# Norms on VectorE, one GpSimd step per rotated tile, filler matmuls and new order tables in a two-layer kernel

## The chip, the cores and the metric

The kernel runs on one core of one Trainium2 chip. The metric is the device time of one execution in microseconds (us), the median of several runs. A core has five engines that each work through a list of their own, in order, and wait for one another on semaphores: TensorE (PE: matmuls and transposes into PSUM banks; PEld are its weight loads), VectorE (DVE), ScalarE (ACT), GpSimd (POOL) and SyncE (SP), which here issues all DMAs.

## The reference

Sixteen sequences of 256 tokens with 128 channels go through two layers, all in fp32. Cut to what is computed:

```
xn = layernorm(x)                       # over the 128 channels
x  = x + attention(xn) + spikes(xn)     # layer 0
xn = layernorm(x)
x  = x + rwkv(xn) + fft_mix(xn)         # layer 1

attention: q (16 heads of 64), k, v (4 heads); rotary turn of q and k;
           softmax(q k^T / 8, causal) v; Wo
spikes:    y = relu(xn Wfc)^2 Wproj; count over 5 steps of a leaky neuron / 5
rwkv:      h = layernorm(xn)*w1+b1; mixes of h and h shifted by a token -> k, v, r
           wkv: a scan over the tokens in exponentials; x2 = xn Wshort + (sig(r)*wkv) Wo
           g = layernorm(x2)*w2+b2; mixes; x2 + sig(gr) * (relu(gk)^2 Wv)
fft_mix:   real(ifft(fft(xn) W)) + bias, which is one 128x128 matrix
```

## The kernel before, in words

The sixteen sequences are worked as 8 chunks of 2 sequences (512 columns). The attention of a chunk is cut into 24 units of 512 score columns, 12 for each sequence. A unit goes round the engines: `score` (PE: scores of two units at once into the two banks `s_bank`, then the causal mask, L590 and L595), `top` (DVE: row maxima `negmax`, L933), `exps` (ACT: exponentials `probs`, L769), `rden` (DVE: reciprocal, L989), `norm` (POOL: `probs` times `rden`, L1150), `turn` (PE: transposes, L607), `copy` (ACT, L785), `weigh` (PE: times v, L625), `leave` (ACT). The next two units' scores need both banks, so PE waits there until `exps` of both is done.

Work runs in passes. In pass c the attention of chunk c is at work, the projections of the next sequence (`ln`, `lna`, `xnT`, `rope0` to `rope4`, `V`, `fc`, `y`) run half a chunk ahead of it, and layer 1 of the chunks c-1 and c-2 (`x1t` ... `kv1`, `fin`) runs beside it. There are the passes start (c = -1), first, second, five equal middle passes (a loop), last (c = 7) and tail, in which only layer 1 of the last two chunks is left, the last chunk cut in two halves (`@0`, `@1`).

What each engine does in what order is written down by hand: tables (`LAGS`, `EACH_SEQUENCE`, `EACH_CHUNK`, `HEAD`, `TAIL`) give every step of every engine a place, counted in units, and `steps_of` sorts the steps of a pass by it. Nothing is reordered when the kernel runs: a step that waits holds up all steps behind it on its engine.

Steps that the change touches:

- A layer norm is a chain: `ln`, `x1s` or `x2s` on DVE (statistics L927 and small sums L907 to L923), the same name on POOL (a power, L1135, and a product, L1137, on 128x2 to 128x8), then the apply step on ACT: `lna`, `x1n`, `x2n`, by `ln_apply` (L758), one instruction for 128 tokens. `x1n` writes two results (`zh_tok`, then `z_tok`). PE then transposes (L541).
- `rope`: DVE writes `direct` and `crossed` (L1006, L1007, 128x512 each), POOL adds the swapped halves of `crossed` in two instructions of 256 columns (L1158), SP then issues four DMAs of 64 KB into `k_rot` or `q_rot` (L499).
- `x_tok` is the only buffer for the 256 rows of the next sequence; SP loads it (`load_tok`, L479) at the place of `ln` in its table.
- Weights are loaded in the order of `EARLY`; DVE splits four of them in two parts (`cut0` to `cut2`, L958 to L964).

Of the kernel before, what the change touches and what calls it, by code (L numbers as in the profile page):

```python
# [43 lines left out]
for b_ in range(NB):  # L44
    for t_ in range(2):
        for g_ in range(2):
# [23 lines left out]
    PE: {"weigh": (-3.08, 3.8, -1.62, 3.47), "score": (0.01, 0.01, 0.01, 0.01), "turn": (3.15, 2.16, 2.77, 2.7)},  # L70
    ACTS: {"exps": (-0.11, -0.8, 0.12, -0.77), "copy": (2.26, 1.96, 2.45, 2.41), "leave": (4.31, 4.42, 0.53, 3.26)},
    DVE: {"top": (0.01, -0.98, 0.52, -0.26), "rden": (1.13, 1.33, 1.62, 1)},
    POOL: {"norm": (0.87, 1.07, 1.88, 1.14)},
# [3 lines left out]
    PE: {"xnT": 2.04, "rope0": 2.78, "rope1": 3.15, "rope2": 5.23, "V": 5.29, "rope3": 6.4, "fc0": 7.69,  # L77
          "rope4": 7.92, "fc1": 9.54, "y": 10.62},
    ACTS: {"lna": 0.81, "xnT": 1.75, "V": 4.56, "fc0": 6.51, "fc1": 9.26, "y": 11.65},
    DVE: {"ln": -0.42, "xnT": 2.39, "rope0": 4.07, "rope1": 4.42, "rope2": 6.43, "rope3": 6.87, "rope4": 8.5},  # L80
    POOL: {"ln": 0.42, "rope0": 4.28, "rope1": 4.93, "rope2": 7.02, "rope3": 7.04, "fc0": 7.21, "rope4": 8.17,
          "fc1": 9.92},
# [1175 lines left out]
```

## Time and profile before

| | |
|---|---|
| median of 3 runs | 750.12 us (748.11 to 751.2) |
| profiled execution | 748.66 us, span of its instructions 746.9 us |
| PE busy | 667.2 us (89%), granted clock 0.968 on the mean |
| DVE busy | 535.8 us (72%) |
| ACT busy | 507.8 us (68%) |
| POOL busy | 518.1 us (69%) |

The span is read in stretches: about 31 us until the first row maxima, 68 us for the first pass, 78 us for the second, five passes of 84 us, some 71 us for the last and 77 us for the tail. Busy shares of the whole span mix these; the stretches below are read each by itself. Times below count from the span's start.

### The profile page before, as it was taken

How to read it: one execution, taken by the hardware profiler on the slowest of the kernel's cores; microseconds unless marked ns; L12 is line 12 of the kernel's file. 1: busy time of each engine (PE TensorE's matmuls, PEld its weight loads, DVE VectorE, ACT ScalarE, POOL GpSimd, SP SyncE). 2: the span in 40 equal slices, each digit the busy share in tenths (PEclk: the TensorE clock that was granted, in tenths of full speed). 3: DMA queues.
4: the chain of work that ended last, by engine and by line, in shares of the span. 5: the costliest groups of instructions: out<-in, count | busy, mean ns of one | idle time of the engine just before them, and what ended most of it. 6: DMA issues, size and time to landing. Idle time of an engine off the chain costs nothing. (4 is left out here: it accounts for less than half of the span.)

```text
span 746.9 us, 14936 instructions
## 1 busy us (share of the span) xinstructions
PE 667.2 (89%) x4250; PEld 452.0 (61%) x4250; DVE 535.8 (72%) x1211; ACT 507.8 (68%) x1628; POOL 518.1 (69%) x556
## 2 busy tenths in 40 slices
PE   4399999889999999899999999899999999897736
PEld 3376677567655667566665667566665667454324
DVE  6255746698768897598768897598767897476581
ACT  1277776868697677867687677867687677874522
POOL 4175957677777788687777778686778778645443
PEclk9599999999999999999999999999999999999877
DMA  7211212021201202021111202021111202000000
GB/s 232 67 46 34 66 29 75 5 63 31 54 26 35 71 18 60 0 60 46 49 28 32 74 14 63 0 56 49 46 32 28 77 13 60 3 14 1 0 14 15
DMA packets 35463, 31.50 MB, mean 42 GB/s; under 512 B 6112, under 2 KB 32480, under 8 KB 35424
## 3 DMA queue, kind: packets, MB, share of 16 engines
q1 hardware_dynamic: 35424, 31.03, 15.4%
q8 instruction: 18, 0.29, 0.2%
q14 instruction: 21, 0.17, 0.1%
HBM read 7.94 MB, written 2.10 MB: 13 GB/s over the span
## 5 line engine op out<-in xcount | busy, mean ns | idle before, releaser
L769 ACT ACTIVATE probs<-s_bank,negmax 128x256 f32<-128x256 f32 (+1 forms) x512 | 208.1, 433 | 94.4 <-DVE negmax L933 94.4
L1150 POOL TENSOR_TENSOR probs<-probs,rden 128x512 f32<-128x512 f32 x192 | 210.8, 1107 | 81.0 <-DVE rden L989 80.9
L933 DVE TENSOR_REDUCE negmax<-s_bank 128x2 f32<-128x512 f32 (+1 forms) x192 | 122.8, 680 | 39.4 <-PE s_bank L595 39.1
L1158 POOL TENSOR_TENSOR direct<-direct,crossed 128x256 f32<-128x256 f32 x160 | 125.2, 807 | 34.4 <-DVE crossed L1007 34.3
L590 PE MATMUL s_bank<-k_rot,q_rot 64*128 64x256 f32 (+1 forms) x1024 | 111.8, 348 | 33.6 <-ACT probs L769 27.2
L785 ACT ACTIVATE probsT<-t_bank 128x512 f32<-128x512 f32 x192 | 118.6, 621 | 20.1 <-PE t_bank L607 19.7
L590 PEld LDWEIGHTS s_bank<-k_rot,q_rot 64*128 64x128 f32 x1024 | 77.4, 191 | 63.2 <-issue 39.2
L607 PE MATMUL t_bank<-ident,probs 128*128 128x128 f32 x768 | 112.5, 276 | 1.5 <-POOL probs L1150 1.5
L769 ACT ACTIVATION_READ_ACCUMULATOR probs<-s_bank,negmax 128x1 f32 x512 | 112.0, 219 | 0.0
L607 PEld LDWEIGHTS t_bank<-ident,probs 128*128 128x128 f32 x768 | 87.7, 140 | 36.4 <-issue 24.6
L625 PE MATMUL o_bank<-probsT,v_sb 128*64 128x256 f32 (+1 forms) x640 | 104.6, 439 | 2.0 <-ACT probsT L785 2.0
L1006 DVE TENSOR_TENSOR direct<-w_bank,rot 128x512 f32<-128x512 f32 x80 | 54.6, 682 | 36.8 <-PE w_bank L552 36.2
L989 DVE RECIPROCAL rden<-den 128x2 f32<-128x2 f32 (+1 forms) x192 | 29.0, 158 | 54.0 <-ACT probs L769 53.7
L1198 POOL TENSOR_TENSOR hid<-hid 128x512 f32<-128x512 f32 (+1 forms) x36 | 37.3, 1040 | 43.3 <-ACT hid L878 43.3
L625 PEld LDWEIGHTS o_bank<-probsT,v_sb 128*64 128x64 f32 x640 | 37.8, 136 | 39.1 <-issue 23.3
L572 PE MATMUL w_bank<-o_T,wo 128*128 128x256 f32 x256 | 59.3, 379 | 0.5 <-ACT y_sb L820 0.5
L1135 POOL TENSOR_TENSOR small<-small,m_half 128x2 f32<-128x2 f32 (+2 forms) x34 | 40.3, 1186 | 24.0 <-DVE small L920 23.4
L1007 DVE TENSOR_TENSOR crossed<-w_bank,rot 128x512 f32<-128x512 f32 x80 | 54.3, 679 | 0.0
L572 PEld LDWEIGHTS w_bank<-o_T,wo 128*128 128x128 f32 x256 | 47.2, 190 | 7.3 <-issue 1.0
L595 PE MATMUL s_bank<-maskb,identb 128*128 128x256 bf16 (+1 forms) x192 | 45.8, 321 | 0.0
L1162 POOL TENSOR_TENSOR hid<-hid 128x512 f32<-128x512 f32 x32 | 36.0, 1124 | 11.5 <-ACT hid L815 10.9
L550 PE MATMUL w_bank<-xnT,wq_upper 128*128 128x256 f32 x128 | 42.3, 331 | 0.2 <-DVE wq_rest L964 0.2
(156 smaller groups left out, 1277.3 us busy)
## 6 DMA issues: line engine op xcount, KB each, us to landing
q_rot<-direct SPq DMA_DIRECT2D x256, 64.0 KB, 2.0
k_rot<-direct SPq DMA_DIRECT2D x64, 64.0 KB, 2.0
x_tok<-in_x_rows SPq DMA_DIRECT2D x16, 128.0 KB, 2.4
x_cm<-in_x_cols SPq DMA_DIRECT2D x8, 256.0 KB, 3.1
out_cols<-fin SPq DMA_DIRECT2D x7, 256.0 KB, 2.1
o_T<-in_wq SPq DMA_DIRECT2D x1, 512.0 KB, 5.2
wo<-in_wo SPq DMA_DIRECT2D x1, 512.0 KB, 6.0
rot<-in_rot SPq DMA_DIRECT2D x1, 384.0 KB, 4.3
```

Of the source, the lines that this page charges most:

```text
L572: ins = mm(w[:, cols], lhsT[:, f, :], rhs[:, f, cols], start=(f == 0), stop=(f == n - 1))
L590: mm(s_bank[(u + lane) % S_BUFS][:, i * nk:(i + 1) * nk], q, k_rot[rows, G, b * S:b * S + nk], start=(i == 0), stop=False, skip_group_chec ...
L595: mm(diag, identb[:], maskb[:].unsqueeze(1).broadcast_to([P, n, P]), start=False, stop=True, skip_group_check=True).then_inc(s_done, 1)
L607: ins = tr(t_bank[u % T_BUFS][:, dst * P:(dst + 1) * P], probs[:, u % P_BUFS, src * P:(src + 1) * P], W["ident"][:])
L625: ins = mm(o_bank[lane * D:lane * D + D, at * P:at * P + n], v_sb[:, b * 2 + kt, head:head + D], probsT[:, (u - 1 + lane) % PT_BUFS, kt * ...
L769: ins = act_fn(p[:, i, :], s[:, i, :], ACT.Exp, bias=negmax[:, u % S_BUFS, i:i + 1], accum_out=den[:, u % P_BUFS, i:i + 1])
L785: act_fn(probsT[:, u % PT_BUFS, :], t_bank[u % T_BUFS][:], ACT.Copy).then_inc(pt_done, 1)
L933: nc.vector.tensor_reduce(negmax[:, u % S_BUFS, 0:n], heads(s_bank[u % S_BUFS], n), AX_X, ALU.max, negate=True).then_inc(negmax_done, 1)
L1006: tt(direct[i % NR][:], w, W["rot"][:, 0, :].unsqueeze(1).broadcast_to([P, 2, S]), ALU.mult).then_inc(rope_prod, 1)
L1007: tt(crossed[i % 2][:], w, W["rot"][:, 1:3, :], ALU.mult).then_inc(rope_prod, 1)
L1150: tt(p, p, rden[:, u % P_BUFS, 0:n].unsqueeze(2).broadcast_to([P, n, 512 // n]), ALU.mult).then_inc(normed_p, 1)
L1158: tt(direct[i % NR][:, odd, :], direct[i % NR][:, odd, :], crossed[i % 2][:, 1 - odd, :], ALU.add).then_inc(rope_done, 1)
```

## The change

- `ln_apply` goes from ACT to DVE, and with it the steps `lna`, `x1n` and `x2n` (128 instructions of 128x128 in all: a `tensor_scalar` with the scale and the shift of each token from `small`). PE's waits for them stay.
- DVE writes `crossed` with its halves swapped, and POOL adds a rotated tile in one instruction of 512 columns in place of two of 256.
- SP loads `x_tok` right after the first rotated tile of a sequence (`rope0`) instead of after the last.
- PE gets eight steps `warm0` to `warm7`: 55 transposes' worth of matmuls of `ident` with `ident` into `s_bank`, whose result nobody reads, 18 before the first scores and 37 in the tail.
- The last pass may now differ from a middle pass: its steps for the chunk before are placed by `TAIL`.
- All order tables have new numbers; `wk` and `wq` are loaded and split ahead of `rot` and `wv`.

```diff
-    SP: {"ln": 0.41, "rope0": 4.14, "rope1": 4.52, "rope2": 5.52, "rope3": 7.37, "rope4": 7.98},
+    SP: {"ln": -9, "rope0": 2.7, "rope1": 4.92, "rope2": 5.52, "rope3": 7.33, "rope4": 7.98},
...
+WARM = {"warm0": 5, "warm1": 7, "warm2": 11, "warm3": 3, "warm4": 10, "warm5": 1, "warm6": 9, "warm7": 9}
...
-CUT = ["wv", "wk", "wq", "wfc"]
-EARLY = [("ident", [P, P]), ("wv", [P, HKV * D]), ("wk", [P, 1, 2, P]), ("rot", [P, 3, S]), ("wq", [P, PAIRS // 2, 2, P]),
+CUT = ["wk", "wq", "wv", "wfc"]
+EARLY = [("ident", [P, P]), ("wk", [P, 1, 2, P]), ("wq", [P, PAIRS // 2, 2, P]), ("rot", [P, 3, S]), ("wv", [P, HKV * D]),
...
-                    elif step.startswith("ln/") and it.kind != "start":
+                    elif step.startswith("ln/") and not (it.kind == "start" and step == "ln/0"):
                         load_tok(it, chunk, int(step[-1]))
...
+            def keep_warm(it, chunk, n):
+
+                wait(pe, exp_done, it.count(chunk, NU, NU if it.kind == "tail" else 0))
+                for _ in range(n):
+                    mm(s_bank[0][:, 0:P], W["ident"][:], W["ident"][:], start=True, stop=True)
...
-            def ln_apply(it, chunk, n, dst, src, second, tiles, each=1, part=0):
-
-
-                act.wait_ge(ln_step[n], it.count(chunk, LN_PARTS[n] * LN_STEPS[n], (part + 1) * LN_STEPS[n]))
-                for j in tiles:
-                    act_fn(dst[:, j, :], src[:, j, :], ACT.Identity, bias=small[n][:, SHIFT2 if second else SHIFT, j:j + 1],
-                           scale=small[n][:, RSTD2 if second else RSTD, j:j + 1]).then_inc(normed[n], each)
...
+            def ln_apply(it, chunk, n, dst, src, second, tiles, each=1, part=0):
+
+
+                dve.wait_ge(ln_step[n], it.count(chunk, LN_PARTS[n] * LN_STEPS[n], (part + 1) * LN_STEPS[n]))
+                for j in tiles:
+                    ts(dst[:, j, :], src[:, j, :], small[n][:, RSTD2 if second else RSTD, j:j + 1],
+                       small[n][:, SHIFT2 if second else SHIFT, j:j + 1], ALU.mult, ALU.add).then_inc(normed[n], each)
...
-                        tt(crossed[i % 2][:], w, W["rot"][:, 1:3, :], ALU.mult).then_inc(rope_prod, 1)
+                        tt(crossed[i % 2][:, ::-1, :], w, W["rot"][:, 1:3, :], ALU.mult).then_inc(rope_prod, 1)
...
-                        for odd in range(2):
-                            tt(direct[i % NR][:, odd, :], direct[i % NR][:, odd, :], crossed[i % 2][:, 1 - odd, :], ALU.add).then_inc(rope_done, 1)
+                        tt(direct[i % NR][:], direct[i % NR][:], crossed[i % 2][:], ALU.add).then_inc(rope_done, 2)
```

Three places of the new order. The first is SP's queue at the start, behind the loads of the weights: `direct0` to `direct4` are the five rotated tiles of the first sequence, `x_tok` the rows of the second. Before:

```order
L518 DMA f_wr<-in_f_wr 128x128
L499 DMA k_rot<-direct0 64x256 x4
L499 DMA q_rot<-direct1 64x256 x4
L499 DMA q_rot<-direct2 64x256 x4
L499 DMA q_rot<-direct3 64x256 x4
L499 DMA q_rot<-direct4 64x256 x4
L485 DMA x_cm<-in_x_cols 128x512
L479 DMA x_tok<-in_x_rows 128x2x128
```

And after:

```order
L535 DMA f_wr<-in_f_wr 128x128
L516 DMA k_rot<-direct0 64x256 x4
L496 DMA x_tok<-in_x_rows 128x2x128
L516 DMA q_rot<-direct1 64x256 x4
L516 DMA q_rot<-direct2 64x256 x4
L516 DMA q_rot<-direct3 64x256 x4
L516 DMA q_rot<-direct4 64x256 x4
L502 DMA x_cm<-in_x_cols 128x512
```

The load of the second sequence's rows stands 17 DMAs earlier; it stands at the same place behind each later `rope0`.

The second is the middle of a middle pass on ACT: `zh_tok` and `z_tok` are the norms `x1n` of the chunk before, the `probs` behind them the exponentials of the units 12 and 13. Before:

```order
L820 ACTIVATE y_sb<-w_bank1 128x256
L750 REGISTER_ALU
L878 ACTIVATE hid1<-w_bank0 128x512
L758 ACTIVATE zh_tok<-z_tok,small1 128x128 x4
L800 ISA
L758 ACTIVATE z_tok<-z_tok,small1 128x128 x4
L764 REGISTER_ALU
L769 ACTIVATE probs,den<-s_bank0,negmax 128x128 x4
L764 REGISTER_ALU
L769 ACTIVATE probs,den<-s_bank1,negmax 128x128 x4
```

After, ACT has no such rows, and on DVE they stand behind the maxima of the same two units (`negmax`), together with `lna` of the next sequence (`x_tok`), and ahead of the reciprocal of unit 12:

```order
L949 TENSOR_REDUCE negmax<-s_bank0 128x4
L948 REGISTER_ALU
L949 TENSOR_REDUCE negmax<-s_bank1 128x4
L943 TENSOR_SCALAR zh_tok<-z_tok,small1 128x128 x4
L943 TENSOR_SCALAR z_tok<-z_tok,small1 128x128 x4
L943 TENSOR_SCALAR x_tok<-x_tok,small0 128x128 x2
L1005 RECIPROCAL rden<-den 128x4
L959 TENSOR_SCALAR total<-y_sb 128x512
```

Ten instructions went from ACT to DVE, from ahead of two units' exponentials to behind two units' maxima.

The third is DVE in the first half of a middle pass, after: the second layer-1 norm (`small2`, `g_tok`) stands right behind the sums that POOL turns into its scale, with one reciprocal between them, and ahead of a rotated tile (`direct2`) and of the maxima of the next two units.

```order
L927 REGISTER_ALU
L928 TENSOR_SCALAR small2<-small2 128x4
L1005 RECIPROCAL rden<-den 128x2
L941 REGISTER_ALU
L943 TENSOR_SCALAR g_tok<-g_tok,small2 128x128 x4
L903 REGISTER_ALU
L318 REGISTER_ALU
L1032 TENSOR_TENSOR direct2<-w_bank1,rot 128x512
L1033 TENSOR_TENSOR crossed1<-w_bank1,rot 128x2x256
L1005 RECIPROCAL rden<-den 128x2
L948 REGISTER_ALU
L949 TENSOR_REDUCE negmax<-s_bank0 128x2
```

Before, the four `g_tok` instructions stood on ACT between a `copy` and a `leave`; DVE now waits for POOL there.

## Rows read from the trace of the kernel before

**Rows 1.** Waits in total: engine, line, waited for; us, times, longest.
```profile
PE s_bank L590 <- ACT probs L769: 27.2, 17, 7.9
PE w_bank L550 <- DVE xnT_rest L998: 5.0, 9, 1.5
PE t_bank L607 <- POOL probs L1150: 1.5, 7, 0.4
DVE stats L927 <- DMA x_tok<-in_x_rows: 26.5, 11, 9.1
```
**Rows 2.** Stretches: window, length, busy us and count by engine, PE clock, DMA.
```profile
430.20:514.30 84.10, 80.23 (x526) 53.87 (x524) 66.23 (x147) 62.73 (x201) 65.26 (x67) 1.00 0.15 41
598.70:670.00 71.30, 67.65 (x431) 43.10 (x428) 51.93 (x111) 55.68 (x182) 49.93 (x51) 1.00 0.09 23
670.00:747.00 77.00, 50.44 (x178) 30.58 (x174) 42.73 (x114) 29.19 (x70) 35.37 (x44) 0.82 0.02 8
```
**Rows 3.** Timeline of the head: start, us, engine, instruction, idle before and its releaser.
```profile
22.21 2.08 PE L590 MATMUL s_bank<-k_rot,q_rot 64*128 64x128 f32 x16 [6.34 <-DMA q_rot<-direct]
24.23 1.04 PE L595 MATMUL s_bank<-maskb,identb 128*128 128x512 bf16 x2
26.50 0.46 SPq L479 DMA_DIRECT2D x_tok<-in_x_rows  x1
29.43 0.49 DVE L927 BATCH_NORM_STATS2 stats<-x_tok 128x6 f32<-128x128 f32 x2 [9.06 <-DMA x_tok<-in_x_rows]
30.64 1.28 DVE L933 TENSOR_REDUCE negmax<-s_bank 128x4 f32<-128x512 f32 x2
34.40 2.08 PE L590 MATMUL s_bank<-k_rot,q_rot 64*128 64x128 f32 x16 [7.86 <-ACT probs L769]
```
**Rows 4.** Timeline of the middle of a middle pass.
```profile
469.02 1.65 ACT L758 ACTIVATE zh_tok<-z_tok,small 128x128 f32<-128x128 f32 x4
469.58 1.29 DVE L933 TENSOR_REDUCE negmax<-s_bank 128x4 f32<-128x512 f32 x2 [2.13 <-PE s_bank L595]
470.71 1.65 ACT L758 ACTIVATE z_tok<-z_tok,small 128x128 f32<-128x128 f32 x4
472.26 0.35 ACT L769 ACTIVATE probs<-s_bank,negmax 128x128 f32<-128x128 f32 x1
475.19 1.16 PE L590 MATMUL s_bank<-k_rot,q_rot 64*128 64x128 f32 x16 [1.23 <-ACT probs L769]
```
**Rows 5.** Timeline across the end of that pass.
```profile
507.28 0.38 SPq L479 DMA_DIRECT2D x_tok<-in_x_rows  x1
509.78 0.49 DVE L927 BATCH_NORM_STATS2 stats<-x_tok 128x6 f32<-128x128 f32 x2 [1.18 <-DMA x_tok<-in_x_rows]
517.95 1.16 PE L590 MATMUL s_bank<-k_rot,q_rot 64*128 64x128 f32 x16 [0.90 <-ACT probs L769]
```
**Rows 6.** Timeline, VectorE and GpSimd side by side, and a norm's wait for GpSimd.
```profile
449.27 1.65 ACT L758 ACTIVATE g_tok<-g_tok,small 128x128 f32<-128x128 f32 x4 [0.99 <-POOL small L1137]
473.87 0.41 DVE L943 TENSOR_SCALAR total<-y_sb 128x512 f32<-128x512 f32 x1
503.02 1.22 POOL L1150 TENSOR_TENSOR probs<-probs,rden 128x512 f32<-128x512 f32 x1
503.26 1.26 DVE L1057 TENSOR_SCALAR exps<-gap_y 128x512 f32<-128x512 f32 x1
```
**Rows 7.** Groups by line: shapes, count; busy us, mean ns; idle before.
```profile
L918 DVE TENSOR_SCALAR small<-small 128x2 f32<-128x2 f32 (+1 forms) x34 | 5.6, 163 | 0.0
L1158 POOL TENSOR_TENSOR direct<-direct,crossed 128x256 f32<-128x256 f32 x160 | 125.2, 807 | 34.4 <-DVE crossed L1007 34.3
```
**Rows 8.** Timeline of PE in the tail.
```profile
695.09 6.27 PE L546 MATMUL w_bank<-gmixed,f_wk 128*128 128x512 f32 x8 [2.50 <-DVE gmixed L1096]
704.36 3.67 PE L572 MATMUL w_bank<-hid,f_wv 128*128 128x512 f32 x8
717.74 1.22 PE L707 MATMUL w_bank<-rwkv,a_wo 128*128 128x256 f32 x2 [6.46 <-DVE rwkv L1088]
```

More of the change, by code:

```diff
@@ L69 @@
 LAGS = {
[L70 to L73, printed above, removed]
+    PE: {"weigh": (-4.34, 3.9, -2.88, 3.47), "score": (0.01, 0.01, 0.01, 0.01), "turn": (3.28, 2.29, 2.8, 2.78)},
+    ACTS: {"exps": (-0.19, -0.88, 0.17, -0.76), "copy": (2.59, 2.39, 2.44, 2.3), "leave": (8.1, 4.51, 4.52, 3.34)},
+    DVE: {"top": (0.3, -0.65, 0.45, -0.29), "rden": (1.21, 1.36, 1.66, 1.04)},
+    POOL: {"norm": (1.03, 1.23, 1.82, 1.08)},
     SP: {},
@@ L76 @@
 EACH_SEQUENCE = {
[L77 to L82, printed above, removed]
@@ L83 @@
-    SP: {"ln": 0.41, "rope0": 4.14, "rope1": 4.52, "rope2": 5.52, "rope3": 7.37, "rope4": 7.98},
+    PE: {"xnT": 2.03, "rope0": 2.58, "rope1": 3.15, "rope2": 5.15, "V": 5.46, "rope3": 6.26, "fc0": 7.11,
+          "rope4": 7.85, "fc1": 9.52, "y": 10.54},
+    ACTS: {"xnT": 1.77, "V": 4.43, "fc0": 6.71, "fc1": 8.78, "y": 11.55},
+    DVE: {"ln": -0.82, "lna": 0.79, "xnT": 2.33, "rope0": 3.83, "rope1": 4.12, "rope2": 6.02, "rope3": 6.73,
+          "rope4": 8.31},
+    POOL: {"ln": 0.07, "rope0": 4.04, "rope1": 5.35, "rope2": 6.91, "rope3": 6.91, "fc0": 7.57, "rope4": 8.47,
+          "fc1": 9.84},
@@ new lines @@
+    ACTS: {"xnT/0": -12.92, "V/0": -7.83, "fc0/0": 0.01, "fc1/0": 0.94, "y/0": 3.99, "dft0": 11.52, "dft1": 14.05,
+          "dft2": 15.74},
+    DVE: {"ln/0": -12.21, "lna/0": -11.64, "xnT/0": -11.44, "cut0": -10.45, "cut1": -10.25, "rope0/0": -8.87,
+          "rope1/0": -7.83, "rope2/0": -5.39, "rope3/0": -2.92, "cut2": -0.87, "rope4/0": -0.3},
+    POOL: {"ln/0": -10.01, "rope0/0": -7.94, "rope1/0": -5.19, "rope2/0": -3.8, "rope3/0": -1.64, "rope4/0": -0.58,
+          "fc0/0": 1.58, "fc1/0": 1.58},
@@ L186, in steps_of @@
     found, head, tail = [], HEAD[engine], TAIL[engine]
-    for name, place in places(engine):
-        turn = int(place // NU)
-        if kind != "tail":
+    if kind not in ("last", "tail"):
+        for name, place in places(engine):
+            turn = int(place // NU)
             if 0 <= c - turn < NC and not (c == turn and name in head):
                 found.append((place - turn * NU, -turn, name))
-        elif name + "@0" in tail:
-            if turn == 2:
-                found.append((tail.get(name, place - 2 * NU), OLD, name))
-            found += [(tail[name + "@0"], PREV, name + "@0"), (tail[name + "@1"], THIS, name + "@1")]
-        elif turn == 1:
-            found.append((tail.get(name, place - NU), PREV, name))
     if kind in ("start", "first"):
         found += [(place % NU, -int(place // NU), name) for name, place in head.items() if place // NU == c]
+    if kind in ("last", "tail"):
+        of = []
+        for name, place in places(engine):
+            halves = name + "@0" in tail
+            of += [(place - 3 * NU, NC - 3, name), (tail[name] if halves and name in tail else place - 2 * NU, NC - 2, name)]
+            if halves:
+                of += [(tail[name + "@0"], NC - 1, name + "@0"), (tail[name + "@1"], NC, name + "@1")]
+            else:
+                of.append((tail.get(name, place - NU), NC - 1, name))
+        of += [(place, NC - 1, name) for name, place in tail.items() if name.startswith("warm")]
+        first = (c - NC) * NU
+        found = [(place, chunk - c, name) for place, chunk, name in of
+                 if first <= place and (kind == "tail" or place < 0)]
     return [(chunk, name) for place, chunk, name in sorted(found, key=lambda x: x[0])]
@@ L794, in program @@
                         act_fn(o_T[:, 4 * G:4 * G + 4, at:at + P], heads(o_bank, 4), ACT.Copy).then_inc(oT_ready, 1)
-                    elif name == "lna":
-                        ln_apply(it, chunk, 0, x_tok, x_tok, False, range(S // P), part=b)
-                    elif name == "x1n":
-                        ln_apply(it, chunk, 1, zh_tok, z_tok, True, span.tiles, span.each)
-                        act.wait_ge(normed[1], it.count(chunk, 2 * NT, NT))
-                        ln_apply(it, chunk, 1, z_tok, z_tok, False, span.tiles, span.each)
-                    elif name == "x2n":
-                        ln_apply(it, chunk, 2, g_tok, g_tok, False, span.tiles, span.each)
                     elif name == "xnT":
@@ L992, in program @@
                         ln_stats(it, chunk, 0, x_tok, range(S // P), part=b)
+                    elif name == "lna":
+                        ln_apply(it, chunk, 0, x_tok, x_tok, False, range(S // P), part=b)
+                    elif name == "x1n":
+                        reuse(dve, h_ready, it, chunk, 1, span)
+                        ln_apply(it, chunk, 1, zh_tok, z_tok, True, span.tiles, span.each)
+                        dve.wait_ge(normed[1], it.count(chunk, 2 * NT, NT))
+                        ln_apply(it, chunk, 1, z_tok, z_tok, False, span.tiles, span.each)
+                    elif name == "x2n":
+                        ln_apply(it, chunk, 2, g_tok, g_tok, False, span.tiles, span.each)
                     elif name == "xnT":
```

50 lines of the change are left out of this document (23 added, 27 removed), and 49 rows, old and new, of the table TAIL.

## The prediction

> **What bounds the kernel now.** I read the waits in total first, then the busy times by stretch, then the timeline where the waits are long. TensorE waits long for one thing only: scores wait for exponentials, 27.2 us in 17 places, 7.9 of it in one [rows 1]. Projections waiting for VectorE's split of the transposed rows are next, 5.0 us in 9 places. GpSimd hardly ever holds TensorE up: 1.5 us in all for the scaled probabilities.
>
> The stretches say what is left to win. In a middle pass of 84.1 us TensorE is busy for 80.2, VectorE for 66.2, ScalarE for 62.7, GpSimd for 65.3 [rows 2]. So a middle pass can give back at most 3.9 us by removing waits. In the tail no engine is near full, TensorE is busy for 50.4 of 77 us and its granted clock is 0.82: between the levels 1.0 (2.4 GHz) and 0.5 (1.2 GHz) that is 0.36 of 77, or 28 us, at the lower one.
>
> The timeline shows three causes. In the head the first scores are there at 24.23 + 1.04 = 25.27, but their maxima start at 30.64, because VectorE stands at the statistics of the second sequence, whose load SP issued only at 26.50, behind all the rotated tiles; TensorE's longest wait, 7.86, follows from it [rows 3]. In the middle of each middle pass ScalarE spends 3.3 us on eight norms (1.65 twice) while the maxima are already done, the exponentials start at 472.26, and TensorE then stands for 1.23 [rows 4]. At the end of each middle pass VectorE waits 1.18 for the same kind of load, issued at 507.28 and used at 509.78, the next maxima come late, and TensorE stands for 0.90 [rows 5].
>
> **The change part by part.** The sum is made against the profiled execution, 748.66 us, which is 1.5 below the median of the three runs.
>
> *Loads of rows earlier.* The load goes ahead of 16 tile DMAs and the load of `x_cm`. That takes the 26.5 us in 11 waits of VectorE [rows 1] away. In the head the maxima can start when the scores are there: 30.64 - 25.27 = 5.4 us, less 0.46 because the load now stands in SP's queue ahead of the tiles that the first scores wait for [rows 3]. That is -4.9. The new order of the first weights and of their splits I cost at nothing: the splits now stand behind the norm on VectorE rather than in its wait, but the tiles' DMAs behind them are issued one after the other by SP, which is the later of the two; if that cover is gone the cost is one split, under 1 us. In the five middle passes the 0.90 goes: 5 x 0.90 = -4.5.
>
> *Norms on VectorE.* ScalarE loses 16 instructions in a pass, VectorE gains them. In the middle the exponentials start some 2 us earlier, so the 1.23 goes: 5 x 1.23 = -6.2. The other waits of scores, 27.2 - 7.9 - 4.5 - 6.2 = 8.6 us, lie in the first, second and last pass [rows 1]. The second and the last have the same eight norms ahead of exponentials, the rest has other causes (tiles and mixes ahead of maxima on VectorE), which stay. I take half, -4.3. Of the 5.0 us of projections waiting I take -2.0, since the norm and the split now follow each other on one engine.
>
> What a norm costs VectorE the trace does not show. The nearest rows: a `TENSOR_SCALAR` of 2 columns takes 0.163 [rows 7], one of 512 columns 0.41 when GpSimd is idle, and one of 512 columns 1.26 when a GpSimd step of 1.22 is under way [rows 6]. By columns 128 stand at 0.16 + 0.25/4 = 0.22; ends 0.16 and 1.26. I take 0.22 to 0.45: two of the four places (the eight norms, and the two beside them) lie where VectorE stood idle anyway, with exponentials under way on ScalarE. 16 x 0.45 is 7.2 us in a pass in which VectorE has 84.1 - 66.2 = 17.9 free [rows 2], so nothing of it is counted on the path.
>
> In rows 6 the two engines hold each other up whole: VectorE's step of 512 columns, begun 0.24 after GpSimd's, ends only after GpSimd's has, and takes three times its 0.41. The Trainium skill, SBUF — State Buffer, section Who interferes with whom, has this as a rule: a `tensor_scalar` in a two-port mode and a GpSimd instruction exclude each other, and whichever comes second waits for the other's whole instruction. This trace agrees, with the 1.26. That rule speaks against this change, and is the first rival below.
>
> One new wait I do count. The norm `g_tok` stood on ScalarE, which waited 0.99 there for GpSimd [rows 6]; now VectorE waits, with one reciprocal between, and queued behind it are a rotated tile and the next two maxima. VectorE loses about 1.3 of waiting and 0.9 to 1.8 of norms. TensorE has four projection and output steps to do meanwhile, so I give 0.3 a pass to the path: +1.5; ends 0 and 2.0 a pass.
>
> *One GpSimd step a tile.* 160 steps of 0.807 become 80 [rows 7]. By the 512-column step in rows 6 one of these takes up to 1.22, 80 of them 97.6 against the 125.2 of now, so GpSimd has some 28 us less work. Nobody waits for it for long, so this counts nothing; bounds 0 and -2.
>
> *Last pass.* Its 71.3 us [rows 2] are not bound by TensorE (67.7 busy). The moves I cost at nothing, within 3 either way.
>
> *Tail.* Two runs of eight 512-column matmuls stand there: 6.27 at the low clock and 3.67 at the high one [rows 8]. If the 37 fillers hold the clock there, that run gives 2.6; the waits for `rwkv`, 6.46 long, are where fillers fit. A filler of 128 columns is a quarter of 3.67/8, about 0.11 us, 37 are 4.2 us, nearly all in TensorE's 27 us of idle time; I charge 0.9. Four norm steps on the tail's chain (12 instructions at 0.41) go to VectorE at 0.22: -2.3. Together -4.0. The 18 fillers of the head stand in the 6.34 us before the first scores [rows 3]: nothing.
>
> Sum: 748.66 - 4.9 - 4.5 - 6.2 - 4.3 - 2.0 + 1.5 - 4.0 = 724.3, so **724 us**, 3.3% below the profile and 3.5% below the median.
>
> **The rivals.**
>
> *VectorE becomes the bound (slower).* Each of the 16 norms of a pass meets a GpSimd step and takes 1.26: 20.2 us, VectorE at 86.4 in a pass of 84.1. Its place is where GpSimd has steps queued up: behind the sums for `g_tok` and at the pass's start. It decides from 17.9/16 = 1.1 us a norm. Five passes at 86.4 or a little over, the second and last 2 longer each: +15.5, head -4.9, tail 0: 759 us. For it: the 1.26. Against it: GpSimd is idle for 19 us of a pass, and ten of the norms stand where it waits for VectorE.
>
> *TensorE's waits return elsewhere.* It is busy for 80.2 of 84.1, and each wait that goes lets it run into the next one, for which VectorE, later than before, is to blame. Middle passes stay at 84, the second and last give 3, head and tail as forecast: 748.7 - 4.9 - 3 - 4 = 737 us.
>
> *All waits go.* Middle passes at TensorE's busy time, 5 x 3.9 = -19.5, all 8.6 and 2 of the others, head -6, tail -8 with the clock at 1.0 throughout: 704 us.
>
> *The fillers don't hold the clock.* They are short beside the waits (11 are 1.2 us of 6.46). The 2.6 stays, the fillers cost 1 to 2 more at the low clock: 729 us.
>
> **How the numbers follow.** Forecast 0.48, waits returning 0.22, VectorE bound 0.12, all waits gone 0.10, fillers idle 0.08. A measurement of this kernel can tell 0.5%, about 3.7 us, from no change. All cases but one lie below that; of the second I put 0.05 within it (a new wait that eats the head's gain too), of the first 0.01: faster 0.83, same 0.06, slower 0.11. The range 708 to 746 leaves out most of the slower rival and part of the fastest. The forecast's own range is 716 to 731.
>
> **What would show it.** Right: the first maxima near 26; no wait for `x_tok` over 0.3 on VectorE; middle passes of 81.5 to 82.5 us; exponentials right behind the maxima in their middle; norms of 0.2 to 0.5 on VectorE; a clock above 0.9 in the tail. Wrong: norms of over 0.9, maxima starting later behind `g_tok`, and scores waiting there instead. The forecast falls if middle passes stay at 84 or the first maxima still come after 29.

## The result and the profile after

The changed kernel is slower: 755.08 us (median of 6, 752.67 to 755.85) against 750.14 (748.11 to 751.51), a ratio of 1.0076 with a 95% interval of 1.0058 to 1.0095. Forecast was 724. Its profiled execution took 754.91 us, 6.25 more than the one of before, with a span of 753.1. One execution of e5, below, took 3656.77 us, five times as long as every other, and is left out of all numbers here.

The first view is again the waits in total (engine, line, what was waited for; us, times, longest). These lines of after answer to [rows 1]:

```profile
PE w_bank L573 <- DVE xnT_rest L1024: 9.5, 7, 1.5
PE s_bank L613 <- ACT probs L786: 7.8, 7, 2.3
PE t_bank L630 <- POOL probs L1176: 6.5, 9, 1.3
DVE stats L935 <- DMA x_tok<-in_x_rows: 2.0, 1, 2.0
DVE g_tok L943 <- POOL small L1163: 9.6, 8, 1.4
```

Both kinds of wait that the change was to remove are gone: scores wait 7.8 us for exponentials instead of 27.2, and VectorE waits 2.0 us for rows of `x_tok` (once, for the first load of all) instead of 26.5. Other waits have grown: 4.5 us more for the split of the transposed rows, 5.0 more for GpSimd's scaled probabilities. These three kinds together are some 10 us shorter, and the kernel is slower all the same; the stretches show where the time went (window, length, busy us and count by engine, granted clock, DMA). A middle pass and its two halves, the last pass to its last maxima, and the tail:

```profile
426.36:512.43 86.07, 81.21 (x528) 54.10 (x527) 77.88 (x163) 56.82 (x185) 63.99 (x58) 1.00 0.15 40
426.36:468.62 42.26, 39.59 (x263) 27.73 (x261) 35.81 (x86) 27.35 (x91) 31.98 (x31) 1.00 0.13 34
468.62:512.43 43.81, 41.62 (x266) 26.38 (x266) 42.06 (x78) 29.47 (x94) 32.01 (x28) 1.00 0.16 45
599.64:674.67 75.03, 68.42 (x426) 43.56 (x426) 61.02 (x125) 50.76 (x168) 47.53 (x44) 1.00 0.08 22
674.67:753.20 78.53, 55.25 (x256) 38.65 (x250) 52.00 (x130) 23.33 (x54) 36.35 (x45) 0.89 0.02 7
```

Against [rows 2]: the middle pass is 2 us longer, ScalarE is busy for 5.9 us less, GpSimd for 1.3 less, and VectorE for 11.65 more (77.88 against 66.23). Taken by where the maxima of a pass's first unit start, the 6.25 us come together like this: head -4.7, first pass -2.0, second -1.8, the five middle passes +9.5, the last +4.0, the tail +1.3.

Most of VectorE's 11.65 us, 9.7, are the norms. They are one line (L943), here in a middle pass, with the columns of [rows 7]:

```profile
L943 DVE TENSOR_SCALAR g_tok<-g_tok,small 128x128 f32<-128x128 f32 x4 | 3.7, 994 | 1.4 <-POOL small L1163 1.4
L943 DVE TENSOR_SCALAR x_tok<-x_tok,small 128x128 f32<-128x128 f32 x4 | 3.1, 825 | 0.0
L943 DVE TENSOR_SCALAR zh_tok<-z_tok,small 128x128 f32<-128x128 f32 x4 | 1.8, 520 | 0.0
L943 DVE TENSOR_SCALAR z_tok<-z_tok,small 128x128 f32<-128x128 f32 x4 | 1.1, 342 | 0.0
```

The same instruction on the same number of elements takes 0.34 or 0.99 us. What decides, as e7 below shows, is what GpSimd does beside it. The timeline at the start of the pass, VectorE and GpSimd behind the first two maxima (start, us, engine, line; several of one kind in a row stand as one line, with their count), and the wait of TensorE that follows:

```profile
427.52 1.84 POOL L1205 TENSOR_TENSOR gap_y<-exps,v_sb 128x512 f32<-128x512 f32 x1
428.26 1.65 DVE L1102 TENSOR_TENSOR quot<-quot,exps 128x512 f32<-128x512 f32 x1
429.31 1.63 POOL L1207 TENSOR_TENSOR num<-exps,a_pad 128x512 f32<-128x512 f32 x1
429.83 2.54 DVE L943 TENSOR_SCALAR x_tok<-x_tok,small 128x128 f32<-128x128 f32 x2
431.02 1.26 POOL L1209 TENSOR_TENSOR num<-num,gap_y 128x512 f32<-128x512 f32 x1
432.68 1.74 DVE L1106 RECIPROCAL quot<-quot 128x256 f32<-128x256 f32 x1
434.34 0.62 DVE L949 TENSOR_REDUCE negmax<-s_bank 128x4 f32<-128x512 f32 x1
435.34 0.39 PE L573 MATMUL w_bank<-xnT,wk_upper 128*128 128x256 f32 x1 [1.40 <-DVE xnT_rest L1024]
```

Two norms take 2.54 us: the first ends when GpSimd's step of 429.31 has ended (430.94), the second when the step of 431.02 has (432.28). Behind them stand a reciprocal of 1.74, the maxima of unit 2, and the split for which TensorE waits 1.40. Before, those maxima started 5.18 us after the pass's first ones, and VectorE had stood idle for TensorE ahead of them; now it is 434.34 - 426.36 = 7.98.

### The profile page after: what moved, and what is told of

It reads as the page before. It is cut to its first block and busy times, and to the rows that moved or that the text cites. A ratio compares the mean times of both kernels' runs of the same rounds, so it can differ in the third digit from the quotient of the medians.

```text
span 753.1 us, 15138 instructions
## 1 busy us (share of the span) xinstructions
PE 679.2 (90%) x4360; PEld 463.1 (61%) x4360; DVE 616.7 (82%) x1339; ACT 460.8 (61%) x1500; POOL 507.0 (67%) x476
## 5 line engine op out<-in xcount | busy, mean ns | idle before, releaser
L1176 POOL TENSOR_TENSOR probs<-probs,rden 128x512 f32<-128x512 f32 x192 | 213.3, 1116 | 108.3 <-DVE rden L1005 107.2
L1183 POOL TENSOR_TENSOR direct<-direct,crossed 128x512 f32<-128x512 f32 x80 | 105.5, 1319 | 39.4 <-DVE crossed L1033 27.3
L802 ACT ACTIVATE probsT<-t_bank 128x512 f32<-128x512 f32 x192 | 114.6, 619 | 9.4 <-PE t_bank L630 9.3
L786 ACT ACTIVATION_READ_ACCUMULATOR probs<-s_bank,negmax 128x1 f32 x512 | 108.9, 213 | 0.0
L613 PEld LDWEIGHTS s_bank<-k_rot,q_rot 64*128 64x128 f32 x1024 | 77.4, 191 | 39.0 <-issue 31.5
L573 PE MATMUL w_bank<-xnT,wq_upper 128*128 128x256 f32 x128 | 42.5, 332 | 3.5 <-DVE crossed L1033 3.3
```

What stands on the lines that cost most here:

```text
L613: mm(s_bank[(u + lane) % S_BUFS][:, i * nk:(i + 1) * nk], q, k_rot[rows, G, b * S:b * S + nk], start=(i == 0), stop=False, skip_group_chec ...
L786: ins = act_fn(p[:, i, :], s[:, i, :], ACT.Exp, bias=negmax[:, u % S_BUFS, i:i + 1], accum_out=den[:, u % P_BUFS, i:i + 1])
L802: act_fn(probsT[:, u % PT_BUFS, :], t_bank[u % T_BUFS][:], ACT.Copy).then_inc(pt_done, 1)
L1176: tt(p, p, rden[:, u % P_BUFS, 0:n].unsqueeze(2).broadcast_to([P, n, 512 // n]), ALU.mult).then_inc(normed_p, 1)
L1183: tt(direct[i % NR][:], direct[i % NR][:], crossed[i % 2][:], ALU.add).then_inc(rope_done, 2)
```

## The experiments

The lengths in the table are from the first maxima of one pass to those of the next (or of its half), in the profiled execution; the tail is from the last maxima to the end of the span. A ratio is to the kernel before, timed beside each.

| kernel | ratio (95%) | first half | second half | middle pass | last pass | tail |
|---|---|---|---|---|---|---|
| before | 1 | 39.4 | 45.0 | 84.4 | 71.1 | 77.1 |
| changed | 1.0076 (1.0058 to 1.0095) | 42.3 | 43.8 | 86.1 | 75.0 | 78.4 |
| e1 early load | 0.9874 (0.9842 to 0.9907) | 39.8 | 43.6 | 83.3 | 71.8 | 74.7 |
| e2 norms on ScalarE | 1.0079 (1.0048 to 1.0109) | 39.3 | 46.3 | 85.6 | 74.2 | 77.7 |
| e3 `x_tok` on ScalarE | 0.9888 (0.986 to 0.9917) | 40.8 | 43.4 | 84.2 | 72.7 | 77.4 |
| e4 two-step addition | 1.0094 (1.0062 to 1.0126) | 42.1 | 43.8 | 86.0 | 76.2 | 79.0 |
| e5 `x_tok`, `g_tok` on ScalarE | 0.986 (0.9812 to 0.9908) | 40.0 | 43.6 | 83.6 | 71.8 | 78.9 |
| e6 early load, `z_tok` on VectorE | 0.981 (0.9768 to 0.9853) | 40.1 | 43.5 | 83.5 | 71.2 | 77.5 |
| e7 `wkv4` of GpSimd later | 0.9858 (0.9819 to 0.9897) | 40.1 | 43.8 | 83.9 | 72.8 | 78.3 |
| e8 no fillers | 1.0058 (1.0038 to 1.0078) | 42.3 | 43.8 | 86.1 | 75.0 | 78.0 |
| e9 other form of norm | 1.0096 (1.0061 to 1.0132) | 42.5 | 43.8 | 86.3 | 76.5 | 79.1 |
| e10 e7, `g_tok` on ScalarE | 0.983 (0.9796 to 0.9865) | 39.3 | 43.8 | 83.1 | 71.9 | 79.7 |
| e11 e5, tail's `z_tok` on ScalarE | 0.9841 (0.9816 to 0.9866) | 40.0 | 43.6 | 83.6 | 71.8 | 77.7 |
| e12 all of it | 0.9815 (0.979 to 0.984) | 39.3 | 43.8 | 83.1 | 71.8 | 79.6 |

**e1: the load alone.** Its place in SP's queue, in the kernel before:

```diff
-    SP: {"ln": 0.41, "rope0": 4.14, "rope1": 4.52, "rope2": 5.52, "rope3": 7.37, "rope4": 7.98},
+    SP: {"ln": -9, "rope0": 4.14, "rope1": 4.52, "rope2": 5.52, "rope3": 7.37, "rope4": 7.98},
-                    elif step.startswith("ln/") and it.kind != "start":
+                    elif step.startswith("ln/") and not (it.kind == "start" and step == "ln/0"):
```

> The kernel before with one edit: the load of x_tok goes to the changed kernel's places in SP's queue (after the first rotated tile's place of the start pass, half a pass earlier later on). Theory A, as the prediction has it: the first maxima start at about 26 instead of 30.6 (-4.9), and every middle pass loses its 0.9 of boundary wait (84.4 to 83.5), so about 741 us. Rival: the head gains its 4.7, but VectorE's 1.2 us wait at a pass's end only turns into waiting at the next thing that is late, passes stay at 84.3, and the time is 744 to 746 us.

Measured 737.78 us: as theory A had it, a little more. The first maxima start at 25.5, a middle pass takes 83.3. One moved load gives 1.3%, and the rest of the change costs 2% on top of it (0.9874 to 1.0076). Some 2.4 us of e1's gain lie in the tail (77.1 to 74.7), where the same instructions stand in the same order; that part is not shown to come from the load.

**e2: all norms back on ScalarE**, in the changed kernel, at their places of before.

```diff
-    DVE: {"ln": -0.82, "lna": 0.79, "xnT": 2.33, "rope0": 3.83,
+    DVE: {"ln": -0.82, "xnT": 2.33, "rope0": 3.83,
-    ACTS: {"xnT": 1.77, "V": 4.43, "fc0": 6.71,
+    ACTS: {"lna": 0.81, "xnT": 1.77, "V": 4.43, "fc0": 6.71,
...
```

> The changed kernel with all norms back on ScalarE, at the places they had there before; everything else as changed. Theory A: it is the norms on VectorE that make the changed kernel slower; four of them take 2.54 us behind GpSimd's steps at a pass's start and push the maxima of units 2 and 3 back by 2.8 us. Then middle passes fall from 86.07 to 83.3-84.3 and the time to 738-744 us. Rival B: the new places and the one-step addition of a tile cost the time; then middle passes stay at 85.5-86 us and the time within 750-756 us.

The text on record is wrong in one point: x_tok's norms at a pass's start are two instructions, not four. Measured 754.09 us, so by its own terms theory A fell. The halves say more than the sum: the first half came back (42.3 to 39.3), the second lost 2.5 (43.8 to 46.3). Its timeline on TensorE, with the eight norms on ScalarE ahead of the exponentials again:

```profile
477.05 1.20 PE L613 MATMUL s_bank<-k_rot,q_rot 64*128 64x128 f32 x16 [1.89 <-ACT probs L794]
478.18 1.04 PE L618 MATMUL s_bank<-maskb,identb 128*128 128x512 bf16 x2
470.16:516.50 46.34, 43.00 (x266) 26.80 (x266) 38.83 (x68) 33.23 (x104) 32.07 (x29) 0.96 0.15 42
```

After the wait of 1.89 the mask products take 1.04 instead of 0.61 and the granted clock of this half is 0.96: the wait is followed by a stretch at the low clock. So in the changed kernel's order the norms of `z_tok` are better off on VectorE, and the others on ScalarE. That split is what e3 and e5 test.

**e3: only x_tok's norms back** (the lines of e2 that name `lna`).

> The changed kernel with only the norm of x_tok (four instructions a pass half) back on ScalarE; the norms of z_tok and g_tok stay on VectorE. Theory A1: the norm of x_tok at the pass's start, 2.54 us instead of 0.60 behind a GpSimd step of 4.8, sets the shift; middle passes fall by 2 or more, to 84 us or less, and the time to 741-745 us. Rival A2: the 5.2 us that VectorE spends on g_tok (1.43 of waiting, 3.74 of norms), or the norms of z_tok in the middle, set it; then middle passes stay above 85 us and the time above 749 us.

Measured 739.26, passes of 84.2: A1, though the time fell a little more and the passes a little less (by 1.9) than it said. Again `x_tok` has two norms in a pass's half, four in a pass.

**e4: the addition of a rotated tile in two steps again.**

```diff
-                        tt(crossed[i % 2][:, ::-1, :], w, W["rot"][:, 1:3, :], ALU.mult).then_inc(rope_prod, 1)
+                        tt(crossed[i % 2][:], w, W["rot"][:, 1:3, :], ALU.mult).then_inc(rope_prod, 1)
...
-                        tt(direct[i % NR][:], direct[i % NR][:], crossed[i % 2][:], ALU.add).then_inc(rope_done, 2)
+                        for odd in range(2):
+                            tt(direct[i % NR][:, odd, :], direct[i % NR][:, odd, :], crossed[i % 2][:, 1 - odd, :], ALU.add).then_inc(rope_done, 1)
```

> The changed kernel with GpSimd's addition in two steps of 256 columns again. Theory A: the one step (1.27 alone) saves only 0.15 against two (1.42 alone) and nobody waits for GpSimd, so the middle passes stay at 86 to 86.5 us and the time at 754-758 us. Rival B: the longer step holds VectorE's norms up longer; two short steps let VectorE in between, middle passes fall to 85 or less and the time to 750 us or less.

Measured 754.57, passes of 86.0. The one-step form neither gives nor takes anything.

**e5: `x_tok` and `g_tok` back on ScalarE**, `z_tok` left on VectorE.

> The changed kernel with the norms of x_tok and of g_tok back on ScalarE; only the norms of z_tok, eight a pass in its middle, stay on VectorE. Theory A2 (formed on e2 and e3): VectorE's norms cost where ScalarE would have stood idle (first half of a pass: 39.4 us before, 42.25 changed, 40.8 with x_tok's norms back, 39.3 with all back) and pay where ScalarE is in the way (second half: 46.3 with all on ScalarE, 43.4 to 43.8 with z_tok's on VectorE); the two add up, a middle pass takes 39.3 + 43.4 = 82.7 us and the time is 728-733 us. Rival B: a pass refills what one half gains, the time stays at e3's 737-741 us.

The ratio is 0.986, the median 738.58 us (735.88 to 740.28): the rival by the time. The pass lies between the two: it falls from e3's 84.2 to 83.6, not to 82.7. What the halves gain does not add up in full; a pass near 83 has TensorE busy for 80.5 and no large wait is left to take.

**e6: e1, and `z_tok`'s norms alone to VectorE.**

```diff
-    ACTS: {"x1t": 31.97, "x1n": 35.82, "zhT": 37.49, "zT": 40.28,
+    ACTS: {"x1t": 31.97, "zhT": 37.49, "zT": 40.28,
...
-          "x1/1": 32.21, "x1s": 33.67, "mix": 40.33,
+          "x1/1": 32.21, "x1s": 33.67, "x1n": 36.7, "mix": 40.33,
...
```

> The kernel of e1 (before with the early load) with the norms of z_tok alone moved to VectorE, behind the maxima of unit 13 as in the changed kernel. The prediction's step: the exponentials no longer wait for eight norms on ScalarE, a middle pass loses 1.2 us (83.3 to 82.1) and the time falls from 737.8 to 728-733 us. Rival: the norms on VectorE, 2.98 us there, hold up the sum of spikes and the maxima of units 14 and 15 for as long; passes stay at 83.0-83.5 us and the time at 735-739 us.

Measured 734.99, at the rival's edge, and the middle passes decide for the rival: 83.5 against e1's 83.3. What e6 gains beyond e1 lies in the second pass (76.4 against 78.6) and the last. TensorE's waits of one middle pass, of e1 and then of e6:

```profile
PE s_bank L590 <- ACT probs L769: 1.2, 1, 1.2
PE w_bank L550 <- DVE xnT_rest L998: 0.5, 1, 0.5
...
PE w_bank L550 <- DVE xnT_rest L1007: 2.1, 2, 1.2
PE s_bank L590 <- ACT probs L769: 0.8, 1, 0.8
```

In the middle of the pass the 1.2 for the exponentials is gone and a 1.2 for the split of `xnT`, which now comes late behind the norms, a sum and two maxima on VectorE, has come. There the wait changed its name. The 0.8 for exponentials that e6 shows, and its other wait for the split (0.92 where e1 has 0.50), stand at the pass's start.

**e7: GpSimd idle while VectorE norms x_tok.** One number of the changed kernel, which puts three GpSimd steps behind the probabilities of unit 0:

```diff
-    POOL: {"x1s": 35.38, "diff": 36.15, "wkv2": 46.29, "wkv4": 48.4,
+    POOL: {"x1s": 35.38, "diff": 36.15, "wkv2": 46.29, "wkv4": 49.1,
```

> The changed kernel with one place changed: GpSimd's three long steps of wkv4 (4.8 us) go behind the scaled probabilities of unit 0, which themselves stand behind x_tok's norm on VectorE, so that GpSimd is idle while VectorE applies that norm. Theory A (VectorE's scale-and-shift and a GpSimd step shut each other out): the four norms fall from 2.54 to about 0.6-0.8 us, the maxima of unit 2 come 1.5 us earlier, middle passes fall to 84.3-84.9 us and the time to 744-749 us. Rival: the norm is slow by itself there, or what it gives is taken back by wkv4 being late; middle passes stay above 85.6 us.

Measured 739.76 us, by the ratios 2.2% less than the changed kernel, from one place in GpSimd's queue; that is more than theory A said. The same stretch as above, in e7:

```profile
422.36 0.69 DVE L1102 TENSOR_TENSOR quot<-quot,exps 128x512 f32<-128x512 f32 x1
422.96 0.60 DVE L943 TENSOR_SCALAR x_tok<-x_tok,small 128x128 f32<-128x128 f32 x2
423.73 1.04 POOL L1176 TENSOR_TENSOR probs<-probs,rden 128x512 f32<-128x512 f32 x1 [2.07 <-DVE rden L1005]
424.09 0.42 DVE L1047 TENSOR_TENSOR x<-w_bank,total 128x256 f32<-128x256 f32 x1 [0.44 <-PE w_bank L595]
```

The (two, not four) norms fall from 2.54 to 0.60, as theory A said. The second product ahead of them falls too, from 1.65 to 0.69, which I had not expected: it is a `tensor_tensor`, not a norm. Together 2.9 us, and the pass is 2.15 shorter.

**e8: no fillers** (all eight counts of `WARM` zero).

> The changed kernel without its 55 filler matmuls. As predicted (the fillers hold the clock in the tail, 2.6 won for 0.9 spent): the tail after the last maxima grows from 78.4 to about 80 us and the time to 756-758 us. Rival C: the fillers don't raise the clock over TensorE's working stretches and only take time, the tail shrinks by 0.5 to 2 us and the time to 752-754.5 us.

Measured 753.88, ratio 1.0058 against 1.0076 with overlapping intervals: rival C by the time, and the fillers are worth nothing that can be measured. But they do raise the clock, which rival C denied: the tail's is 0.89 with them and 0.82 without, in tails of 78.4 and 78.0 us. And they do take time. In the tail, changed kernel and then e8:

```profile
698.64 2.84 PE L569 MATMUL w_bank<-gmixed,f_wk 128*128 128x512 f32 x6 [1.22 <-DVE gmixed L1122]
702.50 1.02 PE L569 MATMUL w_bank<-gmixed,f_wk 128*128 128x512 f32 x2
706.38 0.69 PE L558 MATMUL w_bank<-ident,z_tok 128*128 128x128 f32 x2 [2.86 <-DVE z_tok L943]
706.86 2.89 PE L565 MATMUL s_bank<-ident 128*128 128x128 f32 x14
709.59 0.38 PE L558 MATMUL w_bank<-ident,zh_tok 128*128 128x128 f32 x2
...
674.10:752.10 78.00, 50.42 (x182) 30.13 (x176) 51.51 (x131) 23.56 (x54) 36.59 (x45) 0.82 0.02 7
698.07 4.54 PE L569 MATMUL w_bank<-gmixed,f_wk 128*128 128x512 f32 x6 [1.49 <-DVE gmixed L1122]
705.82 0.44 PE L558 MATMUL w_bank<-ident,z_tok 128*128 128x128 f32 x2 [1.91 <-DVE z_tok L943]
707.10 0.41 PE L558 MATMUL w_bank<-ident,zh_tok 128*128 128x128 f32 x2 [0.84 <-ACT tanh_r L866]
```

Six of the eight instructions of `f_wk` take 2.84 with the fillers and 4.54 without, 1.7 us won. But the seven fillers of `warm1` stand behind the wait for `z_tok`, not in it, and the transposes of `zh_tok` start 3.2 us after those of `z_tok` instead of 1.3. One filler is also two instructions (14 for 7), 0.2 each here at the low clock and 0.11 at the high one (18 take 2.17 us in the head). In the head they move the low clock to the wrong place. The scores of unit 2 in the changed kernel, and in e8:

```profile
30.20 2.08 PE L613 MATMUL s_bank<-k_rot,q_rot 64*128 64x128 f32 x16 [2.27 <-ACT probs L786]
...
30.17 1.16 PE L613 MATMUL s_bank<-k_rot,q_rot 64*128 64x128 f32 x16 [1.31 <-ACT probs L786]
```

Without fillers the projections ahead of this wait ran at the low clock (0.41 each instead of 0.28), the wait was shorter by as much, and the scores behind it, which count, ran at the high one. The first pass is 1.5 us shorter in e8.

**e9: every norm in another form**, at the same place.

```diff
-                    ts(dst[:, j, :], src[:, j, :], small[n][:, RSTD2 if second else RSTD, j:j + 1],
-                       small[n][:, SHIFT2 if second else SHIFT, j:j + 1], ALU.mult, ALU.add).then_inc(normed[n], each)
+                    stt(dst[:, j, :], src[:, j, :], small[n][:, RSTD2 if second else RSTD, j:j + 1],
+                        small[n][:, SHIFT2 if second else SHIFT, j:j + 1].broadcast_to([P, P]), ALU.mult, ALU.add).then_inc(normed[n], each)
```

> The changed kernel with every norm on VectorE in another form at the same place: scalar_tensor_tensor with the shift read as a broadcast second operand, instead of tensor_scalar. In the changed kernel a lone norm takes 0.34, and beside a GpSimd step it ends 0.05 to 0.10 us after that step has. Theory A (tensor_scalar and a GpSimd step shut each other out, whole): this form shares with GpSimd instead, norms take 0.25 to 0.5 each, the four of g_tok 2 us or less instead of 3.74, the two at a pass's start 1 us or less instead of 2.54, GpSimd's steps beside them 1.3 to 1.5 instead of 1.04; middle passes fall to 84-85 us and the time to 742-750 us. Rival (any VectorE step of these tiles waits for GpSimd, whatever its form): norms and passes stay as they are, 86 us and 753-757 us.

The rival, clearly, and even a little above its range: 757.77 us, passes of 86.3. The four norms of `g_tok` beside GpSimd's steps, in e9:

```profile
447.72 1.27 POOL L1183 TENSOR_TENSOR direct<-direct,crossed 128x512 f32<-128x512 f32 x1
447.80 3.91 DVE L943 SCALAR_TENSOR_TENSOR g_tok<-g_tok,small 128x128 f32<-128x128 f32 x4 [1.43 <-POOL small L1163]
448.95 1.31 POOL L1213 TENSOR_TENSOR fin<-fin,x_sb 128x512 f32<-128x512 f32 x1
```

3.91 instead of 3.74. My belief that only `tensor_scalar` is shut out, and that other forms share with GpSimd, is refuted for this form.

**e10: e7, with `g_tok`'s norms back on ScalarE.**

> The kernel of e7 (wkv4's steps on GpSimd behind the scaled probabilities of unit 0) with the norms of g_tok back on ScalarE as well. Theory A: what is left of the loss in a pass's first half (40.09 us in e7, 39.3 with all norms on ScalarE) is the norms of g_tok on VectorE, 1.43 of waiting for GpSimd and 3.74 of norms; the first half falls to 39.3-39.6, a middle pass to 83.2-83.5, the time by 3-5 us to 734-738. Rival: TensorE's other work covers them (no wait of TensorE follows the norms but one of 0.54); first half and time stay, 40.1 us and 738-741 us.

Measured 737.49 (0.983): theory A on the passes, 39.3 and 83.1; of the 5 us that they and the last pass give, the tail took 1.3 back.

**e11: e5, with `z_tok`'s norms of the tail on ScalarE.**

> The kernel of e5 (only z_tok's norms on VectorE in the loop) with z_tok's norms of the tail on ScalarE. In the changed kernel's tail four of them took 3.95 us, one to each of four GpSimd steps of 1.04, and TensorE waited 2.86 for them. Theory A: that wait goes, the tail after the last maxima falls from e5's 78.9 to 75-77 us, and the time to 732-736 us, the fastest of all. Rival: the tail's end is set by the chain of the weighted sums on VectorE, which starts after k is there; ScalarE's norms (0.4 each) take the place of the wait, and the time stays at e5's 736-740 us.

Measured 737.82 (0.9841). The tail fell from 78.9 to 77.7; by the interval this is no different from e5. TensorE's wait at that place fell from 2.86 to 1.30 and is now for another step of ScalarE, while its waits for `gmixed` grew from 1.7 to 4.1 in the tail: part of the mechanism of A, the size of the rival.

**e12: e10, with e11's edit and without the head's fillers.**

> The kernel of e10 with two more edits: z_tok's norms of the tail on ScalarE (as in e11) and no filler matmuls in the head (warm6 and warm7 are 0; the tail's stay). Theory: the parts add up. The first pass loses 1.5 us, as in e8, where TensorE's low clock fell on the wait ahead of the second scores and not on the scores; the tail falls from e10's 79.7 to about 77.7 us, as in e11; the middle passes stay at 83.1. Together 3.5 us less than e10: 732-736 us, the fastest or level with e6. Rival: the start of the second pass or the tail takes it back, 736-739 us.

Measured 735.37 us, 0.9815 (0.979 to 0.984). The time is in the theory's range, but only one of its two parts came: the first pass fell by the 1.5 that were expected; the tail did not fall (79.6). It is level with e6 and 1.9% faster than the kernel before, 2.6% faster than the changed one. Its middle pass:

```profile
416.47:499.54 83.07, 80.76 (x528) 54.30 (x527) 71.01 (x159) 58.31 (x189) 63.00 (x58) 1.00 0.15 41
```

## Why the prediction was wrong, step by step

**Loads of rows earlier: right.** Forecast -4.9 in the head and 0.9 in each middle pass. The first maxima start at 25.94 instead of 30.64 in the changed kernel, and e1, which has this part alone, gains 5.1 there and 1.0 a pass. It also gains 1.6 in the first pass, for which the sum had no term.

**Norms on VectorE: the step that failed.** The prediction took 0.22 to 0.45 a norm, 7.2 us a pass, and said of them that "nothing of it is counted on the path", because VectorE had 17.9 us free and two of the four places lay where it stood idle. A norm that meets no wide GpSimd step takes 0.34, inside the range. But the 16 take 3.7 + 3.1 + 1.8 + 1.1 = 9.7, and 1.4 of waiting. More than the size, the place was wrong: the two of `x_tok` stand between a pass's first two maxima and the third, with GpSimd's three steps of `wkv4` beside them. e7 frees that place and gives 2.15 a pass; e10 takes the norms of `g_tok` away and gives another 0.85. Forecast for both was +0.3.

**The exponentials' 1.23 a pass: did not come.** The wait itself went, as forecast. e6 shows that the pass keeps its length, because the same norms, 3 us in the middle, make VectorE late for TensorE's next need, the split of `xnT`. This is the second rival, "waits return elsewhere", in one place. The -2.0 for the projections' waits for that split missed for the same reason: they grew by 4.5. Per middle pass the parts are these: load -1.0, `x_tok`'s norms and what stands beside them +2.15, `g_tok` +0.85, all the rest (e12's 83.07 against e1's 83.32) -0.25. They close with the measured 86.1 - 84.4 = 1.7 by the way they are taken, since the last is what is left over; what counts is that it is small.

**The first rival** had the mechanism and both places, with a chance of 0.12, but not the point from which it decides. It said that VectorE must be full (1.1 us a norm) before a pass grows. VectorE was busy for 77.9 of 86.1 us, the mean norm took 0.61, and the pass had grown: what counts is whether maxima stand behind the blocked norms, not the engine's sum. The Trainium skill, SBUF — State Buffer, section Who interferes with whom, was cited with its rule for two-port modes, and the trace agrees for GpSimd's steps of 512 columns: two norms take 0.60 alone and 2.54 beside them. For a layer norm's power on 4 columns it does not, as the last section shows, and the trace decides. The same section of the Trainium skill also says that a VectorE instruction with two SBUF inputs contends with a GpSimd instruction that reads SBUF. I had not weighed that sentence. e9 agrees with it (3.91 for four norms with a second input), and so does the product in e7's stretch (1.65 beside GpSimd, 0.69 alone).

**One GpSimd step a tile: counted at nothing, and worth nothing (e4).** Its line in a middle pass answers to the second of [rows 7]; 1.33 us for one step, a little more than the 1.22 taken. GpSimd's busy time fell by 11 us in all (518.1 to 507.0), not by the 28 forecast:

```profile
L1183 POOL TENSOR_TENSOR direct<-direct,crossed 128x512 f32<-128x512 f32 x10 | 13.3, 1331 | 3.2 <-issue 1.9 <-DVE crossed L1033 1.3
```

**Second and last pass (-4.3): wrong, +2.2.** The second gave 1.8, but the last, whose moves were counted at nothing "within 3 either way", lost 4.0; e7 takes 2.2 of that back by the same one place, e10 another 1.0.

**Tail (-4.0): wrong, +1.3.** The clock rose as forecast (0.82 to 0.89), and the run of eight `f_wk` instructions takes 2.84 + 1.02 = 3.86 instead of the 6.27 of [rows 8]. But the fillers were mis-sized: 0.11 us each was taken, and one is two instructions of 0.11 to 0.21, so the 37 of the tail keep TensorE busy for 12.1 us and not 4.2, some of it ahead of work that is ready. By e8 the tail without fillers, at a clock of 0.82, is 0.4 us shorter: what the clock gave there did not reach the tail's end. And the norms, forecast at 0.22 each and -2.3 in all, meet GpSimd's four steps in a row:

```profile
702.21 4.03 POOL L1223 TENSOR_TENSOR hid<-hid 128x512 f32<-128x512 f32 x4
702.37 1.96 DVE L943 TENSOR_SCALAR zh_tok<-z_tok,small 128x128 f32<-128x128 f32 x2 [0.46 <-POOL small L1163]
704.42 1.90 DVE L943 TENSOR_SCALAR z_tok<-z_tok,small 128x128 f32<-128x128 f32 x2
```

Four norms, four GpSimd steps: one each, 0.97 us a norm.

What stays open: how much of a tail's length is its clock. It differs by 2.4 us between the kernel before and e1, whose tails hold the same instructions in the same order, so tails that differ by less than that, the +1.3 of the change among them, are not told apart here. That the forecast -4.0 did not come is clear.

## What to carry to other kernels

Before moving a short step to VectorE, look in the timeline at what GpSimd runs at that very place: beside a queue of wide GpSimd steps, N short steps can cost N GpSimd steps, as the four norms of the tail did, and the cheap remedy can be to move GpSimd's steps by one place. Free time of an engine over a pass says nothing about a step that stands ahead of what another engine waits for. And change one thing at a time: here one moved load was worth 1.3%, and the rest of the change took it away again with interest.

## What the runs showed of the hardware

The norms, products and mixes of VectorE and the 512-column steps of GpSimd do not slow each other down by a share; they take turns, instruction by instruction, and both pay. In the changed kernel's middle pass, VectorE and GpSimd over the mixes:

```profile
478.31 4.06 DVE L1056 SCALAR_TENSOR_TENSOR mixed<-diff,vecs,h_pad 128x512 f32<-128x512 f32 x3
478.90 1.48 POOL L1223 TENSOR_TENSOR hid<-hid 128x512 f32<-128x512 f32 x1
480.34 1.48 POOL L1176 TENSOR_TENSOR probs<-probs,rden 128x512 f32<-128x512 f32 x1
```

Three mixes take 4.06 (2.05 in the kernel before, where no step of GpSimd stood beside most of them), and GpSimd's steps 1.48 instead of 1.04. Not every step of GpSimd does this. The power and the product of a layer norm on 2 or 4 columns held no norm up; in the tail four norms ran at their usual pace beside such a step of 1.05:

```profile
693.89 1.05 POOL L1161 TENSOR_TENSOR small<-small,m_half 128x4 f32<-128x4 f32 x1 [0.17 <-DVE small L931]
694.05 1.11 DVE L943 TENSOR_SCALAR g_tok<-g_tok,small 128x128 f32<-128x128 f32 x4
```

The four norms of `zh_tok` in a middle pass show both: three beside such steps take 0.34 each, the fourth, beside a scaling of `probs`, takes 1.06. Nor is all of VectorE's work touched: the maxima, which read the scores' bank, took 0.62 to 0.69 whatever GpSimd did, and the reciprocal of 1.74 ran across a GpSimd step of 1.04 that kept its length. The same section of the Trainium skill says of reductions that they never contend. These figures agree, for reductions that read a PSUM bank; the kernel has none over SBUF.
